# A sixteen-step scan-and-attention pipeline on one core, with its work dealt out anew over the steps

### What is the reference?

```python
x = x + scan(layernorm(x))          # h = exp(dt*A)*h + dt*B*x ; y = sum_n h*C + D*x ; A_bar per state n
n2 = layernorm(x)
rw = gating(n2)                     # softmax over the chosen ones of 16 experts, [b, t, e]
q, k, v = (einsum('bte,bted->btd', rw, einsum('btc,ecd->bted', n2, p)) for p in (q_proj, k_proj, v_proj))
attn = softmax(causal(q @ k.T / 8)) @ v                      # [b, t, 64]
mixed = attn[:, :, None, :] * rw[..., None]                  # [b, t, 16, 64]
x = x + einsum('bted,edc->btc', mixed, o_proj)
```

### Which lines change?

Input statistics of a batch are taken in step 13 of the iteration before, not in step 0. Gating runs in steps 4 and 5 (before: in 5) with its end still in step 6. The transposes for the experts' input move from step 3 to 2. Three experts are left over to the next iteration, in steps 0, 2 and 3 (before: two, in steps 0 and 3); the split input therefore gets two buffers. The attention's output is made transposed, once for each half of the partitions, and the normalized gate weights are turned by 4 transposes, stored to DRAM and spread over the partitions by DMA. GpSimd multiplies the two straight into the output projection's operand, so that the 32 transposes and the eight copies out of PSUM are gone. The scale of the scores is put into q with its sign turned, which drops one small VectorE operation for each tile. The `stand` increments between waits are gone.

```diff
--- before.py
+++ after.py
 BG = 4
-EXPERTS_AT = {7: [0, 1], 8: [2], 9: [3], 10: [4], 11: [5, 6], 12: [7], 13: [8, 9], 14: [10, 11], 15: [12, 13]}
-LATE_AT = {0: [14], 3: [15]}
+EXPERTS_AT = {6: [0], 7: [1], 8: [2], 9: [3], 10: [4], 11: [5], 12: [6, 7], 13: [8], 14: [9, 10], 15: [11, 12]}
+LATE_AT = {0: [13], 2: [14], 3: [15]}
+LATE_COMBINE_AT = {1: [13], 2: [14], 3: [15]}
 LATE = [e for es in LATE_AT.values() for e in es]
-FIRST_EXPERT = min(EXPERTS_AT)
-TURN_AT = {0: 0, 1: 1, 3: 2, 5: 3}
-OUT_AT = {1: 0, 2: 1, 4: 2, 6: 3}
+FIRST_EXPERT = 7
+MIX_AT = {2: 2, 3: 3}
+OUT_AT = {0: 0, 1: 1, 4: 2, 5: 3}
...
         x2a = sb("x2a", [P, T, D])
-        xhi = sb("xhi", [P, CH, L], F16)
-        xlo = sb("xlo", [P, CH, L], F16)
+        xhi = sb("xhi", [P, 2, CH, L], F16)
+        xlo = sb("xlo", [P, 2, CH, L], F16)
         top8 = sb("top8", [P, T, 8])
...
-        mix = late[:, 0:2 * NE * HD].rearrange("p (k e d) -> p k e d", k=2, e=NE)
+        spread_rw = late[:, 0:2 * T * L].rearrange("p (k j c) -> p k j c", k=2, j=KO)
+        rw_rows = nc.dram_tensor("rw_rows", (NE, L), F32, kind="Internal").ap()
...
         rs = sb("rs", [P, T])
         rinv = sb("rinv", [P, T])
         rwn = sb("rwn", [P, T, NE])
-        at = sb("at", [P, T, HD])
+        rwT = sb("rwT", [NE, L])
+        atT = sb("atT", [P, L])
+        vv = sb("vv", [P, T, 2, HD])
         mixT = sb("mixT", [P, 2, KO, P])
         outt = sb("outt", [P, T, D])
...
-                    for g in range(NS // BG if not isinstance(i, int) or i >= 0 else 1):
+                    spread(i, 0)
+                    if i + 2 < NB:
+                        e.wait_ge(pool_prep, step(POOL_PREP, "yinit", i + 1))
+                        load_x(i + 2)
+                    for g in range(1, NS // BG - 1 if i >= 0 else 1):
                         spread(i, g)
+                if "attend" in on:
+                    wait_read(e, i, "rw")
+                    for k in range(2):
+                        wait(e, rw_spread[k], (i - 2) * 32)
+                    e.dma_start(rw_rows, rwT[:]).then_inc(rw_stored, 16)
+                    wait(e, rw_stored, (i - 1) * 16)
+                    for k in range(2):
+                        wait_filled(e, i, "pv" if k else "pt23")
+                        for odd in range(2):
+                            rows = rw_rows.rearrange("(j h) t -> h j t", h=2)[odd][:, k * 2 * P:(k + 1) * 2 * P]
+                            e.dma_start(spread_rw[odd * HD:(odd + 1) * HD, k],
+                                        rows.partition_broadcast(HD)).then_inc(rw_spread[k], 16)
+                if "prepare" in on and (not isinstance(i, int) or i >= 0):
+                    spread(i, NS // BG - 1)
...
                 if t >= 2:
-                    wait_filled(pool, i, f"mix{t - 2}.1")
+                    wait_filled(pool, i, f"op{t - 2}")
                 elif not isinstance(i, int) or i > 2:
-                    wait_filled(pool, i, f"mix{t + 2}.1")
-                g.tensor_tensor(mix[:, t % 2], at[:, t, :].unsqueeze(1).broadcast_to([P, NE, HD]),
-                                rwn[:, t, :].unsqueeze(2).broadcast_to([P, NE, HD]),
-                                ALU.mult).then_inc(mixed, 1)
+                    wait_filled(pool, i, f"op{t + 2}")
+                if t % 2 == 0:
+                    pool.wait_ge(rw_spread[t // 2], (b + 1) * 32)
+                g.tensor_tensor(mixT[:, t % 2], atT[:, t * P:(t + 1) * P].unsqueeze(1).broadcast_to([P, KO, P]),
+                                spread_rw[:, t // 2, :, t % 2 * P:(t % 2 + 1) * P], ALU.mult).then_inc(mixed, 1)
...
-                    if "output" in on and n in (1, 2):
-                        mix_heads(i, i - 3, n + 1)
+                    if "output" in on and n in MIX_AT:
+                        mix_heads(i, i - 3, MIX_AT[n])
...
+                    if "attend" in on and n == 10:
+                        wait(pool, vec_att, step(VEC_ATT, "rinv", i - 2))
+                        wait(pool, rw_kept, i - 1)
+                        if "attend" in before:
+                            wait_filled(pool, i - 1, "rw")
+                        g.tensor_tensor(rwn[:], rwb[:], over_experts(rinv[:]), ALU.mult).then_inc(rwn_done, 1)
                     if "attend" in on and n in (14, 15):
                         if n == 14:
-                            wait(pool, vec_att, step(VEC_ATT, "rinv", i - 2))
-                            stand(pool)
-                            wait(pool, rw_kept, i - 1)
-                            g.tensor_tensor(rwn[:], rwb[:], over_experts(rinv[:]), ALU.mult).then_inc(rwn_done, 1)
-                            wait(pool, rwn_done, i - 1)
-                            stand(pool)
                             wait_read(pool, i, "pv")
                         mix_heads(i, i - 2, n - 14)
...
                             scale_c(i, n - 1)
+                    if "project" in on and n == 3:
+                        for k in range(CH):
+                            wait_filled(act, i, f"xh.{k}")
+                            a.activation(xhi[:, (i - 1) % 2, k, :], shared(f"xh.{k}")[:], ACT.Copy).then_inc(act_proj, 1)
...
+                            wait(act, rw_stored, (i - 2) * 16)
+                            empty(i, "rw", rwT[:], shared("rw")[0:NE, :])
                             empty(i, "pt1", pt[:, 1, P:L], shared("pt1")[:, 0:L - P])
                             empty(i, "pt0", pt[:, 0, :], shared("pt0")[:])
                         if n == 12:
...
                             wait(act, mixed, (i - 2) * T)
-                            empty(i, "pv", at[:], shared("pv")[:, 0:T * HD].rearrange("p (t d) -> p t d", t=T))
+                            empty(i, "pv", atT[:], shared("pv")[:])
...
                         if n == 5:
-                            empty(i, "q", qT[:], shared("q")[0:HD, :])
+                            for k in range(2):
+                                wait_read(act, i, f"e{NE - 1}.{k}")
+                            a.activation(vv[:], qkv[:, :, 2 * HD:3 * HD].unsqueeze(2).broadcast_to([P, T, 2, HD]),
+                                         ACT.Copy).then_inc(v_twice, 1)
+                            wait_filled(act, i, "q")
+                            a.activation(qT[:], shared("q")[0:HD, :], ACT.Copy,
+                                         scale=-HD ** -0.5).then_inc(freed("q"), 1)
                             empty(i, "k", kT[:], shared("k")[0:HD, :])
...
                                 act.wait_ge(vec_att, step(VEC_ATT, f"nb{t}", b))
                                 w = (t + 1) * P
                                 a.activation(pr[:, t, 0:w], shared(f"s{t}")[:, 0:w], ACT.Exp, bias=nb[:, t:t + 1],
-                                             scale=HD ** -0.5, accum_out=rs[:, t:t + 1]).then_inc(freed(f"s{t}"), 1)
-                    if "output" in on and n in TURN_AT:
-                        t = TURN_AT[n]
-                        if t > 1:
-                            wait_filled(act, i, f"op{t - 2}")
-                        for k in range(2):
-                            what = f"mix{t}.{k}"
-                            empty(i, what, mixT[:, t % 2, 4 * k:4 * k + 4, :],
-                                  shared(what)[:].rearrange("p (c m) -> p c m", c=4))
+                                             scale=-1.0, accum_out=rs[:, t:t + 1]).then_inc(freed(f"s{t}"), 1)
...
+            def input_stats(b):
+                dve.wait_ge(x_loaded, (b + 1) * 16)
+                for t in range(T):
+                    ins = w.bn_stats(st[:, t, :], xt[:, t, :])
+                ins.then_inc(x_stats, 1)
             def moments(i):
                 on = stages_of(i)
...
-                if "prepare" in on:
-                    dve.wait_ge(x_loaded, (i + 2) * 16)
-                    for t in range(T):
-                        ins = w.bn_stats(st[:, t, :], xt[:, t, :])
+                if i == -1:
+                    input_stats(0)
                 if "project" in on:
                     dve.wait_ge(read_out, i * READS)
                     for t in range(T):
                         ins = w.bn_stats(st[:, T + t, :], x2a[:, t, :])
-                ins.then_inc(vec_stat, 1)
-                dve.wait_ge(vec_stat, step(VEC_STAT, "stats", i + 1))
-                stand(dve)
+                    ins.then_inc(x2_stats, 1)
+                    dve.wait_ge(x2_stats, i)
+                if "prepare" in on:
+                    dve.wait_ge(x_stats, i + 2)
...
                 w.tensor_tensor(sel, eq, g1[:, 1], ALU.mult).then_inc(k, 1)
+            def gating_mask(i):
+                b = i - 1
+                k = vec_gate
+                def at_step(name):
+                    dve.wait_ge(k, step(VEC_GATE, name, b))
+                lg, eq, rank, sel, mask = [part(c) for c in range(1, 6)]
+                head = shared("logit")[:, 6 * T * NE:6 * T * NE + T]
+                first = top8[:, :, 0]
                 at_step("take")
```

(108 more changed lines are left out.)

### What does the profiler show before the change?

The page is one execution under the profiler, slowest core; times in us unless marked ns, Lnnn a source line. Parts: engine busy times, 40 slices in busy tenths (PEclk is TensorE's granted clock), DMA queues, the critical chain, the costliest instruction groups (busy, mean ns, idle before and its releaser), DMA issues.

```text
span 1613.9 us, 31443 instructions
## 1 busy us (share of the span) xinstructions
PE 1361.8 (84%) x11380; PEld 1188.0 (74%) x11380; DVE 1289.8 (80%) x2871; ACT 941.3 (58%) x2014; POOL 1267.1 (79%) x638
## 2 busy tenths in 40 slices
PE   2345859898998989898998999898898989999997
PEld 1334848778787877878787787878787787878885
DVE  3867888889888888888888898988888888889530
ACT  2666556574757566574756657575756657474212
POOL 3998878897988887998888899788888799786011
PEclk9955979999999999999999999999999999999998
DMA  4231312131130213113130313113021311210101
GB/s 156 89 144 41 131 42 106 41 119 67 40 146 28 119 41 146 41 72 114 41 145 2 145 41 119 67 40 146 33 114 41 145 41 75 98 40 2 40 1 39
DMA packets 40794, 125.02 MB, mean 77 GB/s; under 512 B 6145, under 2 KB 23746, under 8 KB 32194
## 3 DMA queue, kind: packets, MB, share of 16 engines
q1 hardware_dynamic: 40642, 123.03, 20.2%
HBM read 80.03 MB, written 8.91 MB: 55 GB/s over the span
## 4 chain that ended last, share of the span: by engine, by line
PE 56%; DVE 18%; ACT 12%; issue 8%; POOL 4%; DMA 1%; SPq 0%; DVEq 0%; ACTq 0%; POOLq 0%
PE mb L1114 25%; PE mb L1146 12%; DVE h L875 8%; PE hT L1102 8%; ACT ytmp L601 4%; DVE acc L919 3%; PE mb L1123 3%; PE mb L1218 2%; POOL v L482 2%; POOL yside L494 2%; ACT mixT L616 2%; ACT abar L587 2%; PE mb L1252 1%; PE mb L1244 1%; PE mb L1156 1%
## 5 line engine op out<-in xcount | busy, mean ns | idle before, releaser
L875 DVE TENSOR_TENSOR_SCAN h<-abar,v 128x512 f32<-128x512 f32 x512 | 620.1, 1215 | 10.3 <-POOL v L482 10.3
L587 ACT ACTIVATE abar<-dt,negA 128x512 f32<-128x512 f32 x480 | 333.8, 696 | 400.6 <-DVE h L875 400.4
L1114 PE MATMUL mb<-whi,xhi 128*128 128x192 f16 x2048 | 517.4, 253 | 20.2 <-ACT acc L643 15.3
L494 POOL TENSOR_TENSOR yside<-yside,ytmp 128x768 f32<-128x768 f32 x224 | 410.4, 1832 | 155.7 <-ACT ytmp L601 155.3
L482 POOL TENSOR_TENSOR v<-u,bb 128x1024 f32<-128x1024 f32 x224 | 531.0, 2375 | 0.0
L1114 PE MATMUL mb<-wlo,xhi 128*128 128x192 f16 x2048 | 516.5, 252 | 0.0
L1114 PE MATMUL mb<-whi,xlo 128*128 128x192 f16 x2048 | 516.0, 252 | 0.0
L1102 PE MATMUL hT<-ident,h 128*128 128x128 f32 x2048 | 296.9, 291 | 148.4 <-ACT ytmp L601 97.1
L919 DVE SCALAR_TENSOR_TENSOR acc<-mb,rws,acc 128x192 f32<-128x192 f32 x896 | 315.5, 412 | 125.6 <-PE mb L1114 116.5
L1102 PEld LDWEIGHTS hT<-ident,h 128*128 128x128 f32 x2048 | 246.4, 150 | 187.2 <-DVE h L875 150.9
L601 ACT ACTIVATE ytmp<-hT,ccur 128x256 f32<-128x256 f32 x624 | 248.9, 465 | 49.5 <-PE hT L1102 27.8
(11 more groups left out here) (134 smaller groups left out, 1410.4 us busy)
## 6 DMA issues: line engine op xcount, KB each, us to landing
bb<-b_rows SPq DMA_DIRECT2D x64, 1024.0 KB, 6.0
xt<-x_dram SPq DMA_DIRECT2D x16, 512.0 KB, 5.2
dt<-dt_next SPq DMA_DIRECT2D x16, 512.0 KB, 2.9
u<-u_next SPq DMA_DIRECT2D x16, 512.0 KB, 4.1
late<-x2a SPq DMA_DIRECT2D x16, 512.0 KB, 2.9
late<-late SPq DMA_DIRECT2D x16, 512.0 KB, 4.1
out_dram<-outt SPq DMA_DIRECT2D x16, 512.0 KB, 3.0
late<-Wqkv_dram SPq DMA_DIRECT2D x1, 3072.0 KB, 11.2
```

The lines of the kernel that those rows point to most:

```text
L494: g.tensor_tensor(yside[:], y_next[:, 1:4, :] if n == 0 else yside[:], ytmp[:, n % 2], ALU.add).then_inc(added_c, 1)
L587: a.activation(abar[half][:], src[:, half, :], ACT.Exp, scale=negA[:, half, n:n + 1]).then_inc(abar_done, 1)
L875: w.tensor_tensor_scan(h[:, n % 2, half, :], abar[half][:], v[:, n % 4, half, :], 0.0, ALU.mult, ALU.add).then_inc(scan_done, 1)
L1114: ins = m.matmul(dst, s[:, c, t * P:(t + 1) * P], wt[:, c, e * QKV:(e + 1) * QKV], start=j == 0, stop=j == len(parts) - 1)
```

### How fast was the old version?

| what | before |
|---|---|
| median of 3 runs | 1615.97 us |
| profiled execution | 1615.82 us, span 1613.9 us |
| TensorE matmul busy | 1361.8 us (84%) |
| TensorE weight load busy | 1188.0 us (74%), beside the matmuls |
| VectorE busy | 1289.8 us (80%) |
| GpSimd busy | 1267.1 us (79%) |
| ScalarE busy | 941.3 us (58%) |
| chain that ended last | TensorE 56%, VectorE 18%, ScalarE 12%, issue 8%, GpSimd 4%, DMA 1% |
| 800 to 900 us of the span | TensorE 91.09 us, VectorE 85.06, GpSimd 86.55, ScalarE 63.61; granted TensorE clock 0.97; DMA share 0.21 |

### What happened to the run time?

The edit cost 2.4% of the run time.

The changed kernel takes 1655.78 us (median of 4 runs) against 1615.41 us before; the ratio is 1.0242, 95% interval 1.02 to 1.0285. It is slower. One of the four runs, at 1675.76 us, was disturbed and is left out of the ratio; the profiled execution took 1659.48 us, span 1657.7 us.

A forecast was written before the change was run, and what follows sets the result against it. TensorE was taken to bound the kernel where the change acts; early and late steps together save 5 us an iteration, 65 us over thirteen full iterations, with the end about even: 1550 us, range 1510 to 1595 us.

The forecast's parts named there:

- the early steps: Steps 0 to 6 of each iteration: 1.5 us less in all, though a third expert's combination is done there too.
- the room of the 32 transposes that go: Early steps: dropping each batch's 32 transposes frees about 3.5 us for the expert that moves in.
- the late steps: Late part of each iteration: one expert leaves and four gate-weight transposes come in, 3.5 us less on the path.
- the forecast's 3.96 us each: Late steps: the price of one expert, taken off the path when it goes away, 3.96 us.
- the four transposes that come in: Late steps: four transposes of the gate weights are added, costing half of the 0.87 us that eight take.
- The end of the run: Last batch waits an estimated 8 us for its gate weights' store and spread, about paid back by the missing transposes.
- The danger named: GpSimd in step 14 waits for gate weights; loop loses 8 us against 5 won, ending at 1655 us; slower: 0.08.
- GpSimd's slack: GpSimd has about 12 us of idle time in an iteration, said to speak against the danger named.

### Why was the prediction wrong?

- **Main cause.** The change was forecast at 1550 us and took 1655.78 us, 2.4% more than before. In the iterations with all stages TensorE stood 4.2 us in step 1 before the second output projection and 3.0 us in step 5 before the fourth, for PSUM banks that VectorE had not yet read, and ran projections behind these gaps at a lower granted clock. In the iteration read most closely the two took 6.10 and 5.40 us, against 4.76 and 3.67 us before the change. From 400 to 1300 us TensorE's waits before the projections grew from 4.0 to 67.7 us, and the mean of their matmuls from 405 to 459 ns. With VectorE's two reads put one step earlier in the changed kernel, and nothing else touched, it took 1571.6 us, 0.9736 of the time before (0.9709 to 0.9762).

- **The step that failed** was the forecast that the early steps, 0 to 6, get 1.5 us shorter in each iteration, because the expert that moves in would fill TensorE's gaps and the room of the 32 transposes that go. These steps went from 32.1 to 44.0 us, and TensorE's idle time in them from 3.5 to 11.3 us. The forecast counted TensorE's work and asked whether there was room for it; a wait for a bank stood in the sum at nothing. It did not follow the round of four banks through the new order: expert 13 and the second projection came to share a bank, the third and fourth projection another, and the steps in which VectorE reads them were not moved to suit. The sum of the first left-over expert was even put a step later, and the third projection was still read in step 5 although the fourth had moved up from step 6 to 5. TensorE takes its work in program order, so its wait also holds back the transposes behind it, for which VectorE waits before its next read: VectorE stood 4.1 us right behind the first of these waits (3.2 us at that place before the change).

- **A second slip, in the count of experts.** The forecast had one expert leave the late steps and enter the early ones. By the program's tables two do: expert 13 goes to step 0 and the first expert to step 6. The late steps, forecast at 3.5 us less, became 7.1 us shorter from the state transposes of step 7 on; with two experts at the forecast's 3.96 us each, less 0.44 us for the four transposes that come in, its own prices give 7.5 us. So the price was right, and removing work there did pay. Between the marks of the early steps TensorE was only 4.2 us busier, 3.1 us of it the slower projections, as the first projection now stands ahead of the statistics that are the first mark.

- **The end of the run** was forecast as even, with an estimated wait of 8 us for the gate weights against the missing transposes. From the last statistics on it took 118.4 us instead of 124.0: 5.6 us won. The wait was larger than estimated: GpSimd's product stood 29.0 us in two waits for the gate weights. That the end still got shorter was not forecast, and which part of it paid was not tried.

- **The danger named** was that GpSimd waits in each iteration for the gate weights, which would have given 1655 us. The time is the same and the mechanism is not: GpSimd's product waited 0.0 us from 400 to 1300 us, and with an eighth of the gate weights' DMA traffic the kernel still took 1648.09 us (ratio 1.0206 to the kernel before, against 1.0242). That its price comes out at the measured time is luck; that GpSimd's slack speaks against it was right.

- **The size that remains.** With the two reads moved, the loop takes 88.6 us an iteration against 91.0 before, a gain of 2.5 us where 5 had been forecast. New waits are left there, 1.9 us before the first expert for the bank in which VectorE works on the gate, 1.4 us for ScalarE before the transposes of step 2 and 1.2 us for a bank before expert 14; which of them costs how much was not tried. Each read moved alone gave less than the waits that it took away (30 and 37 us), and both together more than the sum (82 us); that stays open too.

- **Banks and the clock.** The Trainium skill, "Perfetto Trace Analysis", section "Matmuls", says that independent groups of matmuls should rotate through different PSUM banks, so that the emptying of one overlaps with the next group. The trace agrees: the fourth projection followed the third in one bank and stood 3.01 us until it was read. In "TensorE: Matmul & The Clock Gate", section "A second HAM failure mode: psum-queue depth-cycling", it tells of a kernel whose TensorE idles between groups as it cycles through banks, and whose clock goes to and fro with it. The trace agrees here as well: granted clock 0.59 and 0.67 behind the two gaps and 1.00 over the third projection, which had none, though those are single stretches of one iteration.

### What carries over to other kernels?

When work moves between the steps of a software pipeline, write down for each shared buffer who claims it next and in which step its last reader stands. A reader that stands a step too late makes the claimant wait, and with it all the work that stands behind the claimant in program order, which here was work that the reader's own engine needed. Moving work into an engine's gaps pays only if it can start there: look at what frees its output, not only at how busy the engine is. Count the work on both sides of the mark by the program's tables. Where the granted clock falls behind a wait, the wait costs more than its own length, so compare one matmul group's duration with and without a gap ahead of it.

### What did the runs show of the hardware?

The same sixteen fp32 matmuls with their weight loads took 3.65 us without a gap ahead and 6.10 us behind a gap of 4.18 us. What the lower clock adds does not follow from the gap's length alone: behind the same gap of 3.01 us the fourth projection took 5.40 us in the iteration above and 6.63 us in a later one (timeline of the kernel after):

```profile
1098.01 6.63 PE L1154 MATMUL mb<-wo,mixT 128*128 128x256 f32 x16 [3.01 <-DVE outt L1052]
```

The lower granted clock, 0.50 from 689.5 to 692.5 us, is the 1.2 GHz level, 1.00 is 2.4 GHz. The window of the kernel after (length; busy time and count of TensorE's matmuls and weight loads, VectorE, ScalarE, GpSimd; granted clock, DMA share, GB/s):

```profile
689.50:692.50 3.00, 3.00 (x7) 2.46 (x8) 2.35 (x7) 0.74 (x2) 3.00 (x2) 0.50 0.00 0
```

GpSimd's product for the mixture writes as many elements as before, 128x1024, and takes a mean of 2359 ns where it took 1907 ns (the groups from 400 to 1300 us of either kernel). One operand is now read as 1024 different elements of a row; before, both were small and repeated. That this is the reason was not tried.
